# Splitting a step's eight gathers around the first layer's products on GpSimd

## The edit

POOL's step issues its gathers in two parts. Part 0 (four gathers, and in a tile's first steps the waits that belong to them) comes before the products of layer 1, part 1 (the other four) behind them, where all eight were. The numbers of instructions, their operands and the waits stay; only the order on POOL differs, and gather_let_go is incremented once for each part.

```diff
         @block.gpsimd
         def _(pool):
-            def gather(tile, c):
-
-                pool.wait_ge(ids_loaded[c], 16 * tile)
-                if not isinstance(tile, int) or tile > 1:
-                    pool.wait_ge(rows_spread, PPT * tile)
+            def gather(tile, c, part):
+
+                if part == 0:
+                    pool.wait_ge(ids_loaded[c], 16 * tile)
+                    if tile > 1:
+                        pool.wait_ge(rows_spread, PPT * tile)
 
                 pool.sem_inc(gather_let_go, 1)
-                for n in range(TPC * c, TPC * (c + 1)):
+                first = TPC * c + TPC // 2 * part
+                for n in range(first, first + TPC // 2):
                     pool.indirect_dma_start(
                         out=rows[:, n, :], out_offset=None, in_=tables[n],
                         in_offset=bass.IndirectOffsetOnAxis(ap=ids_sb[:, n:n + 1], axis=0),
@@
             def step(tile, j):
                 t = PPT * tile + j - 1
+                if tile + 1 < TILES:
+                    gather(tile + 1, j, 0)
                 if in_range(t) and t >= DVE_PAIRS:
                     slot = t % 2
                     if t == DVE_PAIRS:
@@
                     pool.wait_ge(top_loaded[s], loads)
                     pool.tensor_tensor(z1[0:FIELDS, slot, L1_FULL, :], x4[0:FIELDS, slot, :],
                                        xb[0:FIELDS, s, L1_FULL, :], ALU.mult).then_inc(z1_ready, 1)
-                if not isinstance(tile, int) or tile + 1 < TILES:
-                    gather(tile + 1, j)
+                if tile + 1 < TILES:
+                    gather(tile + 1, j, 1)
```

## The computation

```python
B, F, D, LAYERS = 1024, 32, 16, [64, 64, 64]
e = jnp.stack([tbl_f[ids[:, f]] for f in range(32)], axis=1)      # (1024, 32, 16)
x0 = xk = e
outs = []
for W in (W0, W1, W2):                                          # W: (32, Hk, 64)
    xk = jax.nn.relu(jnp.einsum('bmd,bhd,mhk->bkd', x0, xk, W))
    outs.append(jnp.sum(xk, axis=2))
z = jnp.concatenate(outs, axis=1)                               # (1024, 192)
h = jnp.concatenate([z, dense_ctx], axis=1)                     # (1024, 208)
h = jnp.maximum(h @ W_top1 + b_top1, 0.0)                       # 512
h = jnp.maximum(h @ W_top2 + b_top2, 0.0)                       # 256
y = h @ W_top3                                                  # (1024, 1)
```

## Baseline

| | |
|---|---|
| time, median of 3 runs | 683.58 us (679.94 to 684.76) |
| profiled execution, its own time | 683.95 us |
| its span | 682.1 us |
| granted TensorE clock, mean | 0.972 |
| PE busy | 628.8 us (92%) |
| DVE busy | 590.3 us (87%) |
| POOL busy | 477.5 us (70%) |
| ACT busy | 352.3 us (52%) |
| POOL L328, gathers | x224, 967 ns each, idle before them 74.1 us |
| POOL L383, products of layer 1 | x29, 4561 ns each, idle before them 50.2 us, of it 50.1 for the load of xb |
| POOL L387, the rest of these products | x29, 1272 ns each |
| ACT L415, the spread of the rows | x28, 1096 ns each, idle before them 50.0 us, all for the gathers |

### Its profile

One profiled execution on the slowest core, in us unless ns is written; L12 is line 12 of the kernel. 1 busy time (PEld: TensorE's weight loads), 2 busy tenths in 40 slices (PEclk: granted clock), 3 DMA queues, 4 the chain that ended last, 5 costly groups with the idle time before them and its releaser, 6 DMA issues.

```text
span 682.1 us, 8795 instructions
## 1 busy us (share of the span) xinstructions
PE 628.8 (92%) x3226; PEld 273.1 (40%) x3226; DVE 590.3 (87%) x293; ACT 352.3 (52%) x594; POOL 477.5 (70%) x383
## 2 busy tenths in 40 slices
PE   7869979979999899979999899979998899999998
PEld 6734533423433334423343334423443334333453
DVE  5567969978999899978998999969997999999920
ACT  0504745474555655484555555385545555554522
POOL 7778388888888788887888788877887543520210
PEclk9988989998999999989999999979999899999999
DMA  9577173424444444414444444433443444400000
GB/s 298 139 239 242 49 245 84 141 91 130 144 147 147 147 147 148 146 40 130 146 142 132 146 147 147 147 100 105 137 128 120 143 143 143 143 0 1 2 1 0
DMA packets 55277, 85.75 MB, mean 126 GB/s; under 512 B 12177, under 2 KB 16225, under 8 KB 55106
## 3 DMA queue, kind: packets, MB, share of 16 engines
q1 hardware_dynamic: 47650, 83.22, 36.4%
q0 software_dynamic: 7584, 1.96, 3.3%
HBM read 74.66 MB, written 10.49 MB: 125 GB/s over the span
## 4 chain that ended last, share of the span: by engine, by line
DVE 27%; POOL 20%; PE 18%; issue 15%; DMA 11%; ACT 7%; SPq 1%; ACTq 0%; DVEq 0%; POOLq 0%
DVE z L603 24%; POOL rows L328 13%; PE acc_l L731 9%; DMA rows<-tbl,ids_sb 4%; DMA xb<-wheel 4%; POOL z L383 3%; ACT rows L415 3%; PE acc_l L742 2%; DMA wheel<-x 2%; PE acc_l L716 2%; POOL z L387 2%; POOL zacc L343 2%; SPq L296 1%; ACT xk L438 1%; PE xk L696 1%
## 5 line engine op out<-in xcount | busy, mean ns | idle before, releaser
L603 DVE TENSOR_TENSOR z<-xb,xk 128x2048 f32<-128x2048 f32 x256 | 564.5, 2278 | 50.9 <-ACT xk L438 22.4
L731 PE MATMUL acc_l<-z,w_sb 128*64 128x512 f32 x1920 | 448.8, 609 | 31.0 <-DVE z L603 30.4
L328 POOL DMA_INDIRECT rows<-tbl,ids_sb x224 | 216.5, 967 | 74.1 <-issue 73.5
L731 PEld LDWEIGHTS acc_l<-z,w_sb 128*64 128x64 f32 x1920 | 152.3, 139 | 265.0 <-issue 264.4
L383 POOL TENSOR_TENSOR z<-x,xb 128x2048 f32<-128x2048 f32 x29 | 132.3, 4561 | 50.2 <-DMA xb<-wheel 50.1
L442 ACT ACTIVATE xk<-r 32x512 f32<-32x512 f32 x256 | 151.6, 592 | 15.3 <-DVE z L603 11.5
L424 ACT ACTIVATE r<-acc_l 64x256 f32<-64x256 f32 x72 | 27.3, 380 | 174.0 <-PE acc_l L716 157.3
L716 PE MATMUL acc_l<-z,w_sb 128*64 128x256 f32 (+1 forms) x640 | 90.7, 395 | 10.9 <-DVE z L618 7.2
L716 PEld LDWEIGHTS acc_l<-z,w_sb 128*64 128x64 f32 (+1 forms) x640 | 49.9, 139 | 74.7 <-issue 60.5
L438 ACT ACTIVATE xk<-r 64x512 f32<-64x512 f32 x128 | 76.2, 596 | 6.1 <-DVE z L603 3.6
L343 POOL TENSOR_TENSOR zacc<-zacc,r 128x512 f32<-128x512 f32 (+1 forms) x32 | 41.0, 1282 | 45.9 <-ACT r L428 30.7
(11 more groups left out here) (63 smaller groups left out, 158.5 us busy)
## 6 DMA issues: line engine op xcount, KB each, us to landing
xb<-wheel SPq DMA_DIRECT2D x64, 1024.0 KB, 5.9
wheel<-x SPq DMA_DIRECT2D x160, 64.0 KB
rows<-tbl,ids_sb POOLq DMA_INDIRECT x224
xb<-pack SPq DMA_DIRECT2D x1, 1152.0 KB, 10.1
w_sb<-w_cin SPq DMA_DIRECT2D x2, 512.0 KB, 9.0
ids_wide<-ids_picked SPq DMA_DIRECT2D x1, 640.0 KB, 5.0
xb<-pack SPq DMA_DIRECT2D x1, 640.0 KB, 7.3
ids_wide<-ids_picked SPq DMA_DIRECT2D x1, 576.0 KB, 6.0
```

What stands on the lines that cost most here:

```text
L328: pool.indirect_dma_start(out=rows[:, n, :], out_offset=None, in_=tables[n], in_offset=bass.IndirectOffsetOnAxis(ap=ids_sb[:, n:n + 1], ax ...
L603: nc.vector.tensor_tensor(z[:, n, g % 2, :, :], xb[:, s, v0:v0 + GROUP, :], xk[n][:, u, :].unsqueeze(1).broadcast_to([P128, GROUP, COLS]), ...
L731: last = nc.tensor.matmul(acc[bank][HID * n:HID * (n + 1), :], weights[n][:, k, :], z[:, n, g % 2, v, :], start=k == 0, stop=k == 2 * MT - 1)
```

## Measured

Slower: a run takes 3.4% more time than it did.

The changed kernel takes 707.25 us in the median of 4 runs (703.07 to 709.37), against 684.02 us before. The ratio is 1.0345, 95% interval 1.0282 to 1.0408: slower by 3.4%. The profiled execution took 703.07 us with a span of 701.3 us, 19.2 us longer than that of before.

The account below looks back on a forecast made before the run. POOL and the hand-over between two tiles were taken to pace the kernel. To 683.6 us came 5.8 us at the first hand-over and 12 us for five longer periods: about 702 us, range 693 to 711 us.

Parts of the forecast that it names:

- the sum: Whole kernel: 683.6 + 5.8 + 12, about 702 us.
- What paces the kernel: Long middle part: POOL and the hand-over between two tiles pace the kernel, with a period of 75.05 us.
- The size per tile: Five hand-overs: POOL waits 4.1 us for the spread; each period grows 2.0 to 2.8 us, together 10 to 14.
- The first hand-over: First such step: layer 1's products for pair 3 now come behind POOL's 9.53 us wait, 5.8 us more.
- PE's lateness: Pair 4's products end near 105.6 us; PE's late start should be mostly absorbed at hand-overs, POOL being late too.
- Late products: Later products of layer 1: 0 to 3 us late for PE, inside the longer period.
- The way to the other side: Spread wait short or absorbed, 2.1 us a tile filled: about 673 us; faster by over 1%: chance 0.05.

## Review

### Why the prediction was right

The kernel became 3.4% slower, 707.25 us against 684.02 us; the forecast was 702 us, in a range of 693 to 711. The main cause is the place of one wait. The first gather of a tile must wait until ACT has spread the rows of the tile before out of the one buffer, and the split moved this wait ahead of layer 1's products in the tile's first step. POOL then stood still for 5.73 to 6.14 us at four of five such hand-overs, and for 2.68 us at the first of them, where it had done 5.8 us of products before. With only that first step put back to all eight gathers behind, the kernel took 676.25 us, where the kernel before took 680.34 us beside it; with only that step split, 709.62 us; and with the split everywhere but two row buffers, so that the wait had nothing to wait for, 668.15 us.

That the sum came so near is in part luck. In the profiled executions, 19.2 us apart, the five periods cost 18.3 us where 12 had been reckoned, and the start and the end of the kernel together 0.9 us where 5.8 had been.

**What paces the kernel.** The prediction said that POOL and the hand-over between two tiles do. That held. The time from one tile's spread to the next grew from 75.5 to 79.1 us, five times, and from the last spread to the end all six kernels took nearly the same, 162.4 to 163.6 us. In the changed kernel POOL works from 307.20 us to the issue of the tile's last gather at 374.96 us, 67.8 us where 68.2 were reckoned, with no wait for a load of xb in it. Then 10.6 us pass until the next tile's first gather, since that gather waits for the spread, and the spread for the landing of the last gather. The profile's duration of a gather, 0.95 us, is not its transfer: ACT, which waits for the rows, started to spread them 5.73 us after that issue. The Trainium skill says so too, in Perfetto Trace Analysis, section "DMA Instruction — SWDGE (GPSIMD)": the reported end of such an instruction is that of writing the descriptors and not that of moving the data. The trace agrees: in the kernel before, too, a gather shows 0.95 us and its rows landed 4.62 us after the issue.

**The size per tile.** Forecast were 2.0 to 2.8 us more a period; measured were 3.7 us more. This term was sized too small. From the last gather's issue to the end of the spread it took 9.8 to 10.2 us in tiles 3 to 7, where 8.9 (or 9.6) had been taken from before; the same five tiles of before have 8.9 to 9.8 us, so that 8.9 was the lowest of them. And POOL needed another 0.8 us from the end of the spread to its first gather, for which the sum had nothing. So POOL stood still for about 6 us where 4.1 had been reckoned. On the other side, before had a mean period of 75.5 us where the one taken was 75.05. Two of the five periods after were near 80 us, each with one idle time of 1.86 us between two gathers of one part, where 0.30 us is usual; the same 1.86 us stands twice each in the kernel with the first step put back and in the split one with two buffers, and what makes it stays open.

**The first hand-over.** Forecast were 5.8 us more, for the products of pair 3 that now come behind a wait of 9.53 us. The second tile's spread came 2.1 us later, 143.36 against 141.22 us. But tile 1's spread had come 2.1 us earlier in this execution, 72.03 against 74.11 us, so the way between the two grew by 4.2 us. Why it came earlier is open. PE's lateness was expected to be absorbed, and was, though only just: ACT still stood idle 0.79 us for the gathers there, where it had stood 8.55 us before. Pair 4's matmuls started at 103.16 us, where the products' end had been put near 105.6 and the whole stretch lay 2 us earlier.

**Late products.** They were forecast to be 0 to 3 us late for PE and to hide in the longer period. That held for three of a tile's four steps, where PE waited at most 1.7 us for them, apart from 3.3 us for pair 4, where it had waited 3.75 us before. In the first step it did not: PE waited 5.3 to 8.7 us there in five tiles of six, and 40.5 us in all. DVE's idle time behind PE grew too. That looks like a cause, but it is the same first step seen from another engine. POOL starts the products of that step only after the wait and the gathers. With the products behind four gathers in three steps of four, but not in the first, PE waited 4.3 us, and with two buffers 5.9 us (to each comes one wait near the start that the profile puts down to others, 8.7 and 3.0 us); with the split in the first step alone it waited 46.4 us.

**The way to the other side.** It was put at about 673 us, for the case that the wait for the spread costs nothing and the filled waits for xb come through. The runs that took the wait away show that this gain exists: 676.25 us with the first step put back, 668.15 us with two buffers. The change has both effects, and the loss is the larger. The gain is 1 to 2 us a tile: the period falls from 75.5 to 74.3 us with the split outside the first step, and with two buffers from 75.2 to 73.3 us with the split. The loss is about 6 us a tile, from these 73.3 us to 79.1 us with one buffer.

### What to carry to other kernels

Before an instruction is moved up in an in-order queue, look at the waits that go with it: what stands behind the wait in the new order, and whether the work it is moved past was covering that wait. A wait that shows as zero in the profile may be hidden by exactly that work. Here the same reordering lost 3.4% with one row buffer and gained 1.6% with two, while two buffers alone changed nothing, so a reordering and the buffer that it needs are to be tried together.

### What the runs showed of the hardware

- A wait of POOL on a semaphore raised by ACT showed as "issue" in the profile. Its cause had to be found by the end of ACT's spread, 0.79 or 0.80 us before POOL's gather began at all six such waits of the changed kernel.
- Single idle times of 1.86 us between two neighbouring gathers, where 0.30 us is usual, stood in three split kernels, twice in each. What makes them is open.
- The chain of waits gave the rows of a tile's last gather 4.83 and 4.82 us in the changed kernel and ended these pieces where POOL's idle time began. ACT's spread, which waits for the rows, started 6.09 and 5.73 us after the issue. Such a piece is to be checked against the instruction that waits for the transfer.
